# Attention scores of 24 contraction rows, on four row strips in turn

**Profiler page.** The page is one execution under the profiler, slowest core; times in us unless marked ns, Lnnn a source line. Parts: engine busy times, 40 slices in busy tenths (PEclk is TensorE's granted clock), DMA queues, the critical chain, the costliest instruction groups (busy, mean ns, idle before and its releaser), DMA issues. The chain is left out here.

```text
span 1318.9 us, 25856 instructions
## 1 busy us (share of the span) xinstructions
PE 1008.7 (76%) x6840; PEld 757.6 (57%) x6841; DVE 738.1 (56%) x2321; ACT 569.7 (43%) x1242; POOL 690.6 (52%) x959
## 2 busy tenths in 40 slices
PE   4576664599989888889989897366533999998885
PEld 1254453387878777777877786355531555554443
DVE  5258886265655555555555554377773444444776
ACT  6334553254545444444444453265541444442110
POOL 6277776466656555566555562267770000005885
PEclk9668865599999998999889898555555999999998
DMA  4000000477777777667767673655323222221222
GB/s 135 26 1 0 0 1 0 124 161 181 161 151 169 157 155 157 152 148 141 155 147 158 135 165 65 220 183 188 121 74 106 70 69 68 71 64 47 77 79 64
DMA packets 167605, 143.35 MB, mean 109 GB/s; under 512 B 14209, under 2 KB 158978, under 8 KB 167554
## 3 DMA queue, kind: packets, MB, share of 16 engines
q1 hardware_dynamic: 144306, 122.20, 39.4%
q10 hardware_dynamic: 19152, 12.17, 3.0%
q0 software_dynamic: 4096, 8.40, 2.1%
HBM read 79.79 MB, written 50.33 MB: 99 GB/s over the span
## 5 line engine op out<-in xcount | busy, mean ns | idle before, releaser
L650 PE MATMUL s_ps<-queries,keys 96*128 96x256 f32 (+1 forms) x2048 | 319.1, 301 | 63.1 <-DMA keys<-split_parts 57.6
L650 PEld LDWEIGHTS s_ps<-queries,keys 96*128 96x128 f32 x2048 | 280.3, 201 | 99.3 <-issue 80.5
L765 ACT COPY second_sb<-s_ps 128x768 f32<-128x768 f32 x256 | 204.4, 798 | 254.3 <-PE s_ps L650 250.1
L714 DVE TENSOR_TENSOR prod<-s_ps,second_sb 128x768 f32<-128x768 f32 x256 | 233.5, 948 | 20.6 <-ACT second_sb L765 20.0
L706 DVE TENSOR_TENSOR rot_parts<-job_ps,rot_table 128x512 f32<-128x512 f32 x128 | 88.4, 691 | 260.2 <-PE job_ps L630 260.2
L735 POOL TENSOR_TENSOR rot<-rot_parts 128x256 f32<-128x256 f32 x128 | 93.8, 732 | 193.8 <-DVE rot_parts L706 193.8
L744 POOL TENSOR_SCALAR_AFFINE_SELECT prod<-prod 128x512 f32<-128x512 f32 x256 | 162.2, 634 | 49.3 <-DVE prod L714 46.4
L1411 POOL DMA_INDIRECT f_routed<-expert_results,f_place_at x64 | 69.8, 1091 | 225.7 <-DVE f_place_at L1367 208.4
L630 PE MATMUL job_ps<-n_sb,wproj 128*128 (+1 forms) x512 | 157.7, 436 | 8.9 <-DVE rot_parts L706 8.0
L663 PE MATMUL yT_ps<-prod,vpad 128*32 128x256 f32 (+1 forms) x2048 | 110.3, 333 | 1.5 <-POOL prod L744 1.5
L630 PEld LDWEIGHTS job_ps<-n_sb,wproj 128*128 128x128 f32 x512 | 97.7, 212 | 23.6 <-DVE rot_parts L706 13.0
(11 more groups left out here) (181 smaller groups left out, 1582.1 us busy)
## 6 DMA issues: line engine op xcount, KB each, us to landing
split_parts<-split SPq DMA_DIRECT2D x64, 512.0 KB, 5.6
queries<-split_parts SPq DMA_DIRECT2D x96, 256.0 KB
keys<-split_parts SPq DMA_DIRECT2D x384, 64.0 KB
xs<-expert_rows SPq DMA_DIRECT2D x95, 64.0 KB, 1.7
expert_results<-res ACTq DMA_DIRECT2D x95, 64.0 KB, 1.6
x_sb<-in_L_attn_x SPq DMA_DIRECT2D x16, 256.0 KB, 2.7
xT<-n_sb SPq DMA_DIRECT2D x16, 256.0 KB, 10.2
yT<-n_sb SPq DMA_DIRECT2D x16, 256.0 KB, 2.4
```

The source lines that it names most:

```text
L650: last = pe.matmul(dst[:, i, j * T:j * T + T - j * P], lhsT=keys[bb][0:ROWS, kind, m, 2 * (k % 2) + i, j * P:(j + 1) * P], rhs=queries[bb] ...
L714: dve.tensor_tensor(prod[:, (k // 2) % 2, 2 * (k % 2):2 * (k % 2) + 2, 0:TRI], s1_ps[k % 2][:, :, 0:TRI], second[:, k % 2, :, :], ALU.mult ...
L765: act.copy(second[:, k % 2, :, :], s2_ps[:, :, 0:TRI]).then_inc(second_out, 1)
```

**Starting point.**

| | before |
|---|---|
| median of 3 runs | 1316.24 us (1315.78 to 1329.62) |
| span of the profiled execution | 1318.9 us |
| TensorE matmuls busy | 1008.7 us (76%) |
| TensorE weight loads busy | 757.6 us (57%) |
| VectorE busy | 738.1 us (56%) |
| ScalarE busy | 569.7 us (43%) |
| GpSimd busy | 690.6 us (52%) |
| score matmuls busy, idle before them | 319.1 us, 63.1 us |
| DMA engines' busy share, 300 to 400 us | 0.74 |
| granted TensorE clock, 300 to 400 us | 0.97 |

**Task.**

```python
q1, k1 = (proj(Wq1), proj(Wk1))
q2, k2 = (proj(Wq2), proj(Wk2))
v = proj(Wv)
...
q1, k1 = (_apply_rotary(q1, cos, sin), _apply_rotary(k1, cos, sin))
q2, k2 = (_apply_rotary(q2, cos, sin), _apply_rotary(k2, cos, sin))
s1 = jnp.einsum('bqhd,bkhd->bhqk', q1, k1)
s2 = jnp.einsum('bqhd,bkhd->bhqk', q2, k2)
causal = jnp.tril(jnp.ones((T, T), dtype=bool))
pattern = jnp.where(causal[None, None], s1 / D * (s2 / D), 0.0)
y = jnp.einsum('bhqk,bkhd->bqhd', pattern, v).reshape(B, T, C)
return y @ Wout.T
```

**Patch.** The rows of the projections are put in another order (on the host, with the rotation table to match), so that the split parts of a feature of all eight head pairs lie next to each other. The 128 partitions of the stacked queries and keys become four strips of 32, one for each kind and each head of a pair, and 24 rows of a strip are used. The reload takes each strip in two transfers of 16 and 8 partitions, with 8 KB in a row in each partition; the write to DRAM is made in two halves. Score matmuls contract 24 rows and go over the four strips in turn, and both kinds of a step now wait together for the buffers of both. The key buffers no longer need zeros, and their fill is dropped.

```diff
-            spilled = nc.dram_tensor("split_parts", (UB, 2, 2, 2, P, T), FP32, kind="Internal").ap()
+            spilled = nc.dram_tensor("split_parts", (UB, 2, HALF, 2, 2, P // HALF, T), FP32, kind="Internal").ap()
...
-SLOT_PARTS = ((0, 0), (0, 1), (1, 0))
-SLOTS = len(SLOT_PARTS)
-ROWS = SLOTS * STRIP
+HALF = 2
+PAIRS = H // HALF
+STACKED = 3 * DK
+HIGH_AT = (1, 0)
 TRI = J * (J + 1) // 2 * P
...
         rot = sb("rot", [P, 2, T])
         split = [sb(f"split{bb}", [P, 2, 2, 2, T], FP32R) for bb in range(UB)]
-        queries = [sb(f"queries{bb}", [P, 2, HM, T], FP32R) for bb in range(UB)]
-        keys = [sb(f"keys{bb}", [P, 2, HM, HS, T], FP32R) for bb in range(UB)]
+        queries = [sb(f"queries{bb}", [P, PAIRS, T], FP32R) for bb in range(UB)]
+        keys = [sb(f"keys{bb}", [P, PAIRS, T], FP32R) for bb in range(UB)]
...
-        COPIES = SLOTS + SLOTS * HS
+        COPIES = 2 * 2 * HALF * 2
         SKEW = 2
 
         @block.sync
         def _(sp):
-            sp.wait_ge(keys_zero, 3)
+            def stack(bb, qk, side, kind):
+
+                rows = spilled[bb, qk, side].rearrange("kind part (d x) t -> kind part d (x t)", d=DK)
+                strip = (2 * kind + side) * STRIP
+                into = (queries, keys)[qk][bb][strip:strip + STACKED, :, :].rearrange("p x t -> p (x t)").bitcast(FP32)
+                sp.dma_start(into[0:2 * DK, :], rows[kind].rearrange("part d f -> (part d) f")).then_inc(stacked_in[bb], 16)
+                sp.dma_start(into[2 * DK:STACKED, :], rows[kind, HIGH_AT[qk]]).then_inc(stacked_in[bb], 16)
 
             def turn(t, par, lo, hi):
                 if lo > 0:
...
                     for qk in range(2):
                         sp.wait_ge(rest_done, b * JOBS + 2 * qk + 2)
-                        sp.dma_start(spilled[bb, qk].rearrange("part kind p t -> p part kind t"), split[bb][:, qk, :, :, :].bitcast(FP32)).then_inc(split_out[qk][bb], 16)
+                        for side in range(HALF):
+                            half = slice(side * P // HALF, (side + 1) * P // HALF)
+                            sp.dma_start(spilled[bb, qk, side].rearrange("kind part p t -> p (kind part) t"),
+                                         split[bb][half, qk, :, :, :].rearrange("p kind part t -> p (kind part) t").bitcast(FP32)).then_inc(split_out[qk][bb], 16)
                     wait(sp, s1_done, (b - 1) * STEPS)
                     for qk in range(2):
-                        sp.wait_ge(split_out[qk][bb], t * 16 + 16)
-                        rows = spilled[bb, qk].rearrange("part kind (m i) t -> i part (kind m) t", i=STRIP)
-                        for k in range(SLOTS):
-                            part = SLOT_PARTS[k][qk]
-                            if qk == 0:
-                                sp.dma_start(queries[bb][k * STRIP:(k + 1) * STRIP, :, :, :].rearrange("p kind m t -> p (kind m) t").bitcast(FP32), rows[:, part]).then_inc(stacked_in[bb], 16)
-                            else:
-                                for s in range(HS):
-                                    sp.dma_start(keys[bb][k * STRIP + s * DK:k * STRIP + (s + 1) * DK, :, :, s, :].rearrange("p kind m t -> p (kind m) t").bitcast(FP32),
-                                                 rows[s * DK:(s + 1) * DK, part]).then_inc(stacked_in[bb], 16)
+                        sp.wait_ge(split_out[qk][bb], t * 16 * HALF + 16 * HALF)
+                        for kind in range(2):
+                            for side in range(HALF):
+                                stack(bb, qk, side, kind)
             turns(sp, turn, NU, SKEW)
 
...
                 n = b * STEPS + k
-                m = k // 2
-                for kind, dst, done in ((1, s2_ps, s2_done), (0, s1_ps[k % 2], s1_done)):
-                    if kind == 1:
-                        wait(pe, second_out, n)
-                    else:
-                        wait(pe, prod_done, n - 1)
-                    for i in range(2):
-                        for j in range(J):
-                            last = pe.matmul(dst[:, i, j * T:j * T + T - j * P], lhsT=keys[bb][0:ROWS, kind, m, 2 * (k % 2) + i, j * P:(j + 1) * P],
-                                             rhs=queries[bb][0:ROWS, kind, m, j * P:T], start=True, stop=True)
-                    last.then_inc(done, 1)
+                wait(pe, second_out, n)
+                wait(pe, prod_done, n - 1)
+                banks = (s1_ps[k % 2], s2_ps)
+                for j in range(J):
+                    for kind in (1, 0):
+                        for side in range(HALF):
+                            strip = (2 * kind + side) * STRIP
+                            last = pe.matmul(banks[kind][:, side, j * T:j * T + T - j * P], lhsT=keys[bb][strip:strip + STACKED, k, j * P:(j + 1) * P],
+                                                   rhs=queries[bb][strip:strip + STACKED, k, j * P:T], start=True, stop=True)
+                        if j == J - 1:
+                            last.then_inc((s1_done, s2_done)[kind], 1)
...
                                 pool.wait_ge(high_done, n + 1)
-                                pool.tensor_tensor(split[bb][:, j // 2, 1, j % 2, :], rot[:, j % 2, :],
-                                                   split[bb][:, j // 2, 0, j % 2, :].bitcast(FP32), ALU.subtract).then_inc(rest_done, 1)
+                                high = HIGH_AT[j // 2]
+                                pool.tensor_tensor(split[bb][:, j // 2, j % 2, 1 - high, :], rot[:, j % 2, :],
+                                                   split[bb][:, j // 2, j % 2, high, :].bitcast(FP32), ALU.subtract).then_inc(rest_done, 1)
...
-            act.wait_ge(zero_set, 1)
-            cells = 2 * HM * HS * T
-            act.copy(keys[1][:, :, :, :, :].rearrange("p kind m s t -> p (kind m s t)"), zero[:, :].to_broadcast([P, cells])).then_inc(keys_zero, 1)
-            act.wait_ge(zero_set, 2)
+            act.wait_ge(vpad_zero, 1)
...
                             if k == 1 and at(t):
 
-                                act.wait_ge(split_out[0][bb], t * 16)
+                                act.wait_ge(split_out[0][bb], t * 16 * HALF)
                             if k == 5 and at(t):
-                                act.wait_ge(split_out[1][bb], t * 16)
+                                act.wait_ge(split_out[1][bb], t * 16 * HALF)
                             act.wait_ge(rot_done, (t * UB + bb) * JOBS + j + 1)
-                            act.copy(split[bb][:, j // 2, 0, j % 2, :], rot[:, j % 2, :]).then_inc(high_done, 1)
+                            act.copy(split[bb][:, j // 2, j % 2, HIGH_AT[j // 2], :], rot[:, j % 2, :]).then_inc(high_done, 1)
...
     p = np.arange(P)
+    d = p // PAIRS % DK
     cos, sin = rounded(np.cos(freqs)), rounded(np.sin(freqs))
-    c = cos.T[p % half]
-    s = sin.T[p % half] * np.where(p % DK < half, 1, -1).astype(np.float32)[:, None]
+    c = cos.T[d % half]
+    s = sin.T[d % half] * np.where(d < half, 1, -1).astype(np.float32)[:, None]
     table = np.stack([c, s], 1)
...
-    rows = _np.arange(P)
+    rows = _np.arange(P).reshape(PAIRS, HALF, DK).transpose(1, 2, 0).reshape(P)
     partner = rows ^ (DK // 2)
     projections = [_np.asarray(inputs["L1_attn_" + n]) for n in ("Wq1", "Wq2", "Wk1", "Wk2")]
     laid = {"L0_attn_x": _np.ascontiguousarray(inputs["L0_attn_x"]),
-            "wproj": _np.ascontiguousarray(_np.stack([_np.stack([w.T, w[partner].T], 1) for w in projections], 1)),
+            "wproj": _np.ascontiguousarray(_np.stack([_np.stack([w[rows].T, w[partner].T], 1) for w in projections], 1)),
```

More of the change, by code:

```diff
@@ L565, in phase_attention @@
         wproj, wv, table, consts_in = attention_consts
-        zero = sb("zero", [P, 1])
         xT = sb("xT", [P, 2, UB, T])
@@ L579, in phase_attention @@
         yT_ps = ps("yT_ps", [P, T])
-        zero_set, keys_zero = sem("c_zero"), sem("c_keys_zero")
+        vpad_zero = sem("c_vpad_zero")
         xT_in = [sem("c_xT0"), sem("c_xT1")]
@@ L694, in _ @@
         def _(dve):
-            dve.memset(keys[0][:, 0, :, :, :].bitcast(FP32), 0.0).then_inc(keys_zero, 1)
             dve.wait_ge(consts_in, 48)
@@ L719, in _ @@
         def _(pool):
-            pool.memset(zero[:, :], 0.0).then_inc(zero_set, 1)
-            pool.memset(keys[0][:, 1, :, :, :].bitcast(FP32), 0.0).then_inc(keys_zero, 1)
             for bb in range(UB):
                 last = pool.memset(vpad[bb][:, :], 0.0)
-            last.then_inc(zero_set, 1)
+            last.then_inc(vpad_zero, 1)
             def turn(t, par, lo, hi):
```

**Effect.** The kernel now needs 3.0% more time.

| | before | after |
|---|---|---|
| median | 1321.34 us (4 runs, 1315.78 to 1329.62) | 1360.05 us (4 runs, 1355.26 to 1361.87) |
| ratio, after to before | | 1.030, 95% interval 1.023 to 1.037 |
| span of the profiled execution | 1318.9 us | 1359.5 us |
| first to last start of the score matmuls | 261.2 to 824.8 us | 261.2 to 863.5 us |

The attention stage grew from 563.6 to 602.3 us, by 38.7 us; that is nearly all of the 40.6 us by which the spans differ. The score matmuls themselves became much shorter.

What follows compares the result with a forecast made beforehand. TensorE was taken to bound the attention stage. From 1316 us, 137 came off for 32 shorter batches, 12 were given back for waits for keys, and 5 came off for the zero fill: 1186 us, range 1130 to 1245.

Steps and rivals of the forecast that it cites:

- TensorE bounds it: Attention stage: score matmuls hold TensorE 1.2 us of a 2.2 us step, then a projection job (0.75) or values (0.8).
- 57.6 us of waits for keys: Attention stage before the change: waits for reloaded keys, 57.6 us in all, counted on top of TensorE's work.
- moves the same bytes in longer pieces: Reload of the split parts: same bytes in longer pieces, but a shorter batch leaves it less time.
- 12 us to give back: Allowance added to the forecast time for waits for keys, because a shorter batch leaves the reload less time: 12 us.
- a step's scores: Score matmuls of a step, on four row strips and four PSUM banks, run together and halve to 0.6 us.
- The next limit behind TensorE: Step's round of score, copy of the second kind (0.80 us) and hand-offs, about 1.6 us; 1.65 us a step expected.
- the 13.3 of the sum: Expected batch length in the attention stage: 13.3 us at 1.65 us a step, so 4.3 us less a batch.
- The zero fill: Zero fill of the keys on ScalarE ahead of the stage, 7.0 us, goes; about 5 us of it on the path.
- The prediction's way to slower: Less busy TensorE gets the lower clock for about half the stage, about 1390 us; slower by over 1%: chance 0.08.

**Why the prediction was wrong.**

**Main cause.** The change was forecast to bring the time to 1186 us, and it took 1360.05 against 1321.34. The time of a batch (one of the 32 sequences, in eight steps of two heads) is set mainly by the reload of the split parts of queries and keys from DRAM, in the kernel before as after. The reload took 15.50 us of a batch of 17.6 before, and 17.19 us of 18.8 after. With the reload cut to an eighth of its bytes the changed kernel took 1194.46 us, and the kernel before 1244.24. So faster score matmuls had almost nothing to shorten, and the change made the reload itself longer. Runs that changed only the transfers moved the time with the reload: 0.66 us a batch less by another order of the transfers took 17.6 us off the changed kernel, and 5.38 us more by transfers to 8 partitions added 151.2.

**The step that failed: "TensorE bounds it".** The prediction read a step of 2.2 us as some 2.0 us of TensorE's work with the 57.6 us of waits for keys on top, as the only part that the transfers had. Those waits were where the reload showed, and not its length. With the reload cut, the kernel before ran 15.2 us a batch (1.9 a step) with TensorE busy all the time, against a loop of 17.9 us of transfers: the reload, and 2.4 us until the next is issued. So TensorE's work was sized about rightly, but the two loops were close, and the one of the transfers was the longer. TensorE had a small part in that one: in 11 of the 26 gaps between reloads that were timed, the next reload was held up by a late write of key parts, and these gaps were 1.3 us longer on average than the others, some 0.6 us over all batches. The sign was there: a DMA share of 0.73 from 400 to 500 us, in a stage whose transfers wait for one another. A wait behind one loop can be as short as the difference between two loops, and it doesn't tell how much the other one can give.

**The reload "moves the same bytes in longer pieces", and 12 us to give back.** The waits for keys were to shrink by all but 12 us, and grew from 57.6 to 103.3 us. The bytes are the same, and the longer pieces brought nothing that shows: with the 8 KB pieces cut into 1 KB the changed kernel took 1360.89 us. What longer pieces alone would be worth stays open, since the short ones also took 11 us a batch to issue in place of 6. What the prediction left out is the number of partitions of a transfer. Splitting each 32-partition query transfer of the kernel before in two of 16 cost 6.0% (1411.00 us), and splitting each 16-partition transfer of the changed kernel in two of 8 brought it to 1511.28 us. Before the change half of the reloaded bytes came in transfers to 32 partitions and half in transfers to 8; after it two thirds come in transfers to 16 and a third in transfers to 8. Reload time is nearly all of the miss: of the 174 us between forecast and time, cutting the reload gave 165.6 back (1360.05 - 1194.46). That the transfers to 16 partitions make up the 1.7 us of growth is argued from the run on the kernel before, and from the rate early in a reload (147 GB/s in the changed kernel, 152 in that run, 229 before); the changed kernel was not run with wider ones, since its strips of 24 rows don't offer them.

**What held.** The strips do run together: a step's scores were forecast at 0.6 us and took 0.45, where they had taken 1.22. The Trainium skill, in TensorE: Matmul & The Clock Gate, Part 3, Measured speedup vs the span model, gives 3.07 times for four row strips at 512 columns; this trace shows 1.22 / 0.45 = 2.7, at 256 and 128 columns. The next limit behind TensorE was forecast at 1.65 us a step (eight steps are 13.2 us, and not the 13.3 of the sum, which is worth 3 us), and with the reload cut a batch took 13.6 us, or 1.70 a step. So the chain of copies and products was sized rightly; it did not set the length of a batch, because the reload took longer.

**The zero fill.** About 5 us was forecast for it, and it brought nothing: the first score matmul starts at 261.2 us in both kernels. The first reload was issued 1.1 us earlier, took 1.1 us longer, and landed at 261.1 against 261.0 us.

**The clock.** The prediction's way to slower was a lower clock on a less busy TensorE. The clock did fall, from 0.97 to 0.78 from 400 to 500 us, and behind a wait of 7 us four job matmuls took 2.07 us in place of 1.13. But it is a consequence: with the reload cut, the same matmuls ran at 1.00. How much the slower jobs behind a wait hold up the next write of key parts, and so some of the reloads, no run separates.

**What to carry to other kernels.**

Before speeding up the engine that looks busiest, time the loop of transfers by itself: one batch's transfers from first issue to last landing, and the gap to the next issue. The sum of the two is the length of a batch in any case; with its reload cut, the kernel before had 7.7 and 7.5 us, and TensorE set the time. Where the gap is short, and ends when a transfer behind the last one has landed, a faster engine has little to give. A layout that suits the matmul is paid for by its transfers, so count for each transfer how many partitions it reaches and how many transfer engines it keeps at work, and not only its bytes and the length of its pieces. A kernel run with its transfers made thin, all waits kept, shows in one run whether the transfers bind, and what the rest takes without them.

**What the runs showed of the hardware.**

- Transfers to 16 neighbouring partitions take data in more slowly than transfers to 32: with each query transfer to 32 partitions made as two to 16, 1 KB pieces took 100 ns against 72 with over 16.5 packets in flight, and all packets together moved 152 GB/s against 229 from 2 to 4 us after a reload's first issue. In the changed kernel, with 16 and 8 partitions a transfer and pieces of 8 KB, it was 147 GB/s. The Trainium skill, SBUF — State Buffer, Door 1: The DMA port swizzle, gives 104 GB/s for partitions 0..15 and 189 GB/s for 0..31; the order of the two agrees, while the rates here are higher, with several transfers in flight at once.
- A transfer to 8 partitions keeps half of the transfer engines at work and more such transfers in flight do not fill the other half: with all reload transfers made so, 8.0 packets were in flight on average from 2 to 8 us after a reload's first issue, where the changed kernel had 15.1, and the reload took 22.57 us in place of 17.19. The Trainium skill, DMA: Bandwidth & Descriptors, Why a DMA increments its semaphore by 16 and not by 1, says that a transfer runs on the largest number up to 16 that divides the slowest dimension on both sides, and on the lowest-numbered engines; that run agrees that transfers to 8 partitions share the same half, and which engines these are no run here shows.
- Pieces of 8 KB and of 1 KB came to the same reload, 17.19 and 17.15 us. The engines were less busy with the short ones (a share of 0.75 against 0.81 from 400 to 500 us, at 145 and 143 GB/s), while their issue took 11 us a batch against 6.
- The kernel before itself took medians of 1321.34 to 1335.74 us from chip to chip, which is why ratios are given against runs on the same chip.
